# Moving one layer norm from VectorE to ScalarE and GpSimd, and putting products of high parts first

**Trace summary.** The page is one execution under the profiler, slowest core; times in us unless marked ns, Lnnn a source line. Parts: engine busy times, 40 slices in busy tenths (PEclk is TensorE's granted clock), DMA queues, the critical chain, the costliest instruction groups (busy, mean ns, idle before and its releaser), DMA issues.

```text
span 806.4 us, 13743 instructions
## 1 busy us (share of the span) xinstructions
PE 776.2 (96%) x4866; PEld 629.3 (78%) x4866; DVE 652.4 (81%) x1330; ACT 518.5 (64%) x959; POOL 264.9 (33%) x182
## 2 busy tenths in 40 slices
PE   8999999999999999999999999999999999999987
PEld 7987787878878787887878787787878777777766
DVE  5567897979889797988889797988979789778662
ACT  5554947568494856759495766948486584848340
POOL 2223324342333334332424334143243423324120
PEclk9999999999999999999999999999999999999999
DMA  9885667575757676575856667575766655736011
GB/s 351 286 305 217 202 226 223 181 223 161 238 179 238 186 216 221 162 241 172 245 173 231 206 181 237 159 222 185 240 197 208 211 168 198 248 108 194 1 27 53
DMA packets 63588, 159.65 MB, mean 198 GB/s; under 512 B 22305, under 2 KB 22817, under 8 KB 63521
## 3 DMA queue, kind: packets, MB, share of 16 engines
q1 hardware_dynamic: 62480, 158.10, 61.1%
q10 hardware_dynamic: 1040, 0.69, 0.3%
HBM read 154.57 MB, written 4.19 MB: 197 GB/s over the span
## 4 chain that ended last, share of the span: by engine, by line
PE 82%; DVE 9%; ACT 5%; issue 2%; DMA 1%; POOL 0%; DVEq 0%; SPq 0%
PE bank_self L313 7%; PE bank_self L315 7%; PE bank_self L314 7%; PE bank_scores L343 7%; PE bank_scores L340 7%; PE bank_scores L341 7%; PE bank_cross_out L366 6%; PE bank_cross_out L369 6%; PE bank_cross_out L367 6%; PE bank_self L306 4%; PE bank_transposed L306 4%; PE bank_scores L306 3%; PE bank_self L430 2%; PE bank_self L380 2%; PE bank_self L424 2%
## 5 line engine op out<-in xcount | busy, mean ns | idle before, releaser
L524 ACT ACTIVATE ctx_high<-ctx_raw 128x1024 fp32r<-128x1024 f32 x256 | 268.5, 1081 | 34.3 <-PE bank_scores L343 20.9
L905 POOL TENSOR_TENSOR ctx_low<-ctx_raw,ctx_high 128x1024 fp32r<-128x1024 f32 x64 | 162.9, 2546 | 316.2 <-ACT ctx_high L524 316.1
L679 DVE TENSOR_TENSOR ctx_low<-ctx_raw,ctx_high 128x1024 fp32r<-128x1024 f32 x192 | 237.9, 1249 | 13.8 <-ACT ctx_high L524 13.6
L366 PE MATMUL bank_cross_out<-ctx_high,cross_probT_high 128*128 128x512 f32 x256 | 109.3, 427 | 10.2 <-DVE cross_probT_low L727 10.0
L340 PE MATMUL bank_scores<-ctx_high,cross_qT_high 128*128 128x512 f32 x256 | 107.5, 420 | 0.0
L369 PE MATMUL bank_cross_out<-ctx_low,cross_probT_high 128*128 128x512 f32 x256 | 101.0, 395 | 0.0
L367 PE MATMUL bank_cross_out<-ctx_high,cross_probT_low 128*128 128x512 f32 x256 | 100.4, 392 | 0.0
L343 PE MATMUL bank_scores<-ctx_low,cross_qT_high 128*128 128x512 f32 x256 | 100.4, 392 | 0.0
L341 PE MATMUL bank_scores<-ctx_high,cross_qT_low 128*128 128x512 f32 x256 | 100.0, 390 | 0.0
L313 PE MATMUL bank_self<-wqkv_high,tokensT_high 128*128 128x512 f32 x192 | 76.4, 398 | 0.5 <-DVE tokensT_low L763 0.5
L606 ACT ACTIVATE self_scores<-bank_self,self_max 128x128 f32<-128x128 f32 x256 | 73.4, 422 | 2.5 <-DVE self_max L790 2.5
(11 more groups left out here) (132 smaller groups left out, 1530.6 us busy)
## 6 DMA issues: line engine op xcount, KB each, us to landing
ctx_raw<-ctxT SPq DMA_DIRECT2D x128, 512.0 KB, 4.0
ctx_raw<-ctxN SPq DMA_DIRECT2D x128, 512.0 KB, 4.4
ctx_raw<-wdT SPq DMA_DIRECT2D x12, 512.0 KB, 5.5
x_in<-x SPq DMA_DIRECT2D x16, 256.0 KB, 5.4
expert_A<-expA SPq DMA_DIRECT2D x31, 128.0 KB, 3.2
expert_B<-expB SPq DMA_DIRECT2D x31, 128.0 KB, 3.0
out<-x_normed_third SPq DMA_DIRECT2D x15, 256.0 KB, 5.3
ctx_raw<-wc SPq DMA_DIRECT2D x2, 512.0 KB, 6.6
```

The costliest lines, as they stand in the source:

```text
L366: eng.matmul(bank_o[:, :], ph, vh, start=g == 0 and tile == 0, stop=False)
L524: eng.activation(hi[:, n % SPLIT, :], raw[:, slot, :], ACT.Copy).then_inc(ctx_high, 1)
L679: eng.tensor_tensor(lo[:, n % SPLIT, :], raw[:, C_PLACE[n] % RAW, :], f32(hi[:, n % SPLIT, :]), ALU.subtract).then_inc(low_dve, 1)
L905: eng.tensor_tensor(lo[:, n % SPLIT, :], raw[:, C_PLACE[n] % RAW, :], f32(hi[:, n % SPLIT, :]), ALU.subtract).then_inc(low_pool, 1)
```

**Old kernel.**

| | before |
|---|---|
| median of 3 runs | 809.1 us |
| profiled execution, its own time | 808.47 us |
| its span | 806.4 us |
| granted clock of TensorE, mean | 0.998 of full |
| TensorE busy | 776.2 us (96%) |
| VectorE busy | 652.4 us (81%) |
| ScalarE busy | 518.5 us (64%) |
| GpSimd busy | 264.9 us (33%) |
| chain that ended last | TensorE 82%, VectorE 9%, ScalarE 5%, issue 2%, DMA 1% |
| first value product, line 366 | 256 of mean 427 ns, 10.2 us idle before them |
| second value product, line 367 | 256 of mean 392 ns, no idle time before them |
| first score product, line 340 | 256 of mean 420 ns, no idle time before them |

**Computes.**

```python
x = x + xattn(layernorm(x), ctx)       # softmax(h @ ctx.T) @ ctx, ctx is 2048 x 512 per batch
x = x + attn(layernorm(x), ...)        # 16 heads, low-rank q, k, v, rotary halves, causal; then @ Wc
x = x + ffn(layernorm(x), Wr, A, Bw)   # two of 8 experts of rank 64, chosen by the first token
# layernorm: (x - mean) / sqrt(var + 1e-5)
```

**Patch.**

- The normalization of the first layer norm, x minus mean times inverse root on VectorE, becomes an activation on ScalarE with scale = inverse root and bias = -mean times inverse root. GpSimd makes the bias, in one more operation behind the inverse root. The step z leaves VectorE's list and enters ScalarE's, behind the copy of the batch's last transposed chunk of probabilities.
- In score pieces, value pieces and projections, the products of high parts come first, and the wait for a low part stands only ahead of the first product that reads it. The number of products is the same.
- In self attention, three of the four mask products go ahead of the wait for the keys' copy, and all four ahead of that for the queries'.

```diff
@@ tables (FIRST and LAST change alike)
 ROUND = {
-    "act": "gHrvHHHqkHuHEETExxTmxHmHETxHmmTHQHyHHHnHHfr",
-    "dve": "aLGLgMrQrivLMmLLeMNsTszLsThsLhcTcLhThcclLyLRXLoMnfL",
+    "act": "gHrvHHHqkHuHEETExxTmxHmHETxHmmTzHQHyHHHnHHfr",
+    "dve": "aLGLgMrQrivLMmLLeMNsTsLsThsLhcTcLhThcclLyLRXLoMnfL",
@@ TensorE, project
                 for c in range(KD):
-                    sh, sl = t_hi[:, c * P:(c + 1) * P], t_lo[:, c * P:(c + 1) * P]
-                    wh, wl = w_high[:, c, col:col + D], w_low[:, c, col:col + D]
-                    eng.matmul(bank[:, :], sh, wh, start=c == 0, stop=False)
-                    eng.matmul(bank[:, :], sh, wl, start=False, stop=False)
-                    last = eng.matmul(bank[:, :], sl, wh, start=False, stop=c == KD - 1)
+                    high = t_hi[:, c * P:(c + 1) * P]
+                    eng.matmul(bank[:, :], high, w_high[:, c, col:col + D], start=c == 0, stop=False)
+                    eng.matmul(bank[:, :], high, w_low[:, c, col:col + D], start=False, stop=False)
+                go.wait_ge(tok_low, lows)
+                for c in range(KD):
+                    last = eng.matmul(bank[:, :], t_lo[:, c * P:(c + 1) * P], w_high[:, c, col:col + D], start=False,
+                                      stop=c == KD - 1)
@@ TensorE, score_piece
-                    go.wait_ge(q_low, b + 1)
+                    go.wait_ge(q_high, b + 1)
...
+                go.wait_ge(ctx_high, n + 1)
                 for j in range(2):
-                    kk = 2 * half + j
...
-                    go.wait_ge(ctx_high, n + 1)
-                    eng.matmul(bank, qh, th, start=kk == 0, stop=False)
-                    eng.matmul(bank, ql, th, start=False, stop=False)
-                    go.wait_ge(*low_of(n))
-                    last = eng.matmul(bank, qh, tl, start=False, stop=kk == 3)
+                    eng.matmul(bank, of_q(q1_hi, j), part(hi, j), start=half == 0 and j == 0, stop=False)
+                go.wait_ge(q_low, b + 1)
+                for j in range(2):
+                    eng.matmul(bank, of_q(q1_lo, j), part(hi, j), start=False, stop=False)
+                go.wait_ge(*low_of(n))
+                for j in range(2):
+                    last = eng.matmul(bank, of_q(q1_hi, j), part(lo, j), start=False, stop=half == 1 and j == 1)
@@ TensorE, value_piece
-                if half == 0:
-                    go.wait_ge(probT_low, 4 * b + g + 1)
-                    if b and g == 0:
-                        go.wait_ge(crossed, b)
+                go.wait_ge(probT_high, 4 * b + g + 1)
+                if b and g == 0:
+                    go.wait_ge(crossed, b)
+                go.wait_ge(ctx_high, n + 1)
                 for u in range(2):
-                    tile = 2 * half + u
...
-                    go.wait_ge(ctx_high, n + 1)
-                    eng.matmul(bank_o[:, :], ph, vh, start=g == 0 and tile == 0, stop=False)
-                    eng.matmul(bank_o[:, :], pl, vh, start=False, stop=False)
-                    go.wait_ge(*low_of(n))
-                    last = eng.matmul(bank_o[:, :], ph, vl, start=False, stop=g == NCH - 1 and tile == 3)
+                    eng.matmul(bank_o[:, :], of_p(pT_hi, u), part(hi, u), start=i == 0 and u == 0, stop=False)
+                go.wait_ge(*low_of(n))
+                for u in range(2):
+                    eng.matmul(bank_o[:, :], of_p(pT_hi, u), part(lo, u), start=False, stop=False)
+                go.wait_ge(probT_low, 4 * b + g + 1)
+                for u in range(2):
+                    last = eng.matmul(bank_o[:, :], of_p(pT_lo, u), part(hi, u), start=False,
+                                      stop=i == NPT - 1 and u == 1)
@@ TensorE, project_in (project_out alike)
-                    go.wait_ge(tok_low, 2 * b + 1)
+                    go.wait_ge(tok_high, 2 * b + 1)
@@ TensorE, self_scores
-                go.wait_ge(kT_ready, b + 1)
-                go.wait_ge(qT_ready, b + 1)
...
-                for j in range(4):
+                for j in (1, 2, 3, 0):
+                    if j == 0:
+                        go.wait_ge(kT_ready, b + 1)
                     eng.matmul(bank_b[j][:, :].rearrange("p (g t) -> p g t", g=HG), ident_b[:, :],
                                mask_b[:, :].unsqueeze(1).to_broadcast([P, HG, T]), start=True, stop=False)
+                go.wait_ge(qT_ready, b + 1)
@@ ScalarE (the function leaves VectorE)
+            def first_norm(b):
+                go.wait_ge(rstd_first, b + 1)
+                if b:
+                    go.wait_ge(q_turned, b)
+                eng.activation(xn1[:, :], x_in[:, b % 2, :], ACT.Identity, bias=st[:, 0, 12:13],
+                               scale=st[:, 0, 11:12]).then_inc(normed_first, 1)
@@ GpSimd, first_root
-                inverse_root(0, var_first, b, rstd_first)
+                s = st[:, 0, :]
+                go.wait_ge(powm_set, 1)
+                go.wait_ge(var_first, b + 1)
+                eng.tensor_tensor(s[:, 11:12], s[:, 10:11], powm[:, :], ALU.pow).then_inc(root_first, 1)
+                go.wait_ge(root_first, b + 1)
+                eng.tensor_scalar(s[:, 12:13], s[:, 8:9], s[:, 11:12], -1.0, ALU.mult, ALU.mult).then_inc(rstd_first, 1)
```

More of the change, by code:

```diff
@@ L45 @@
           "mrSeSsTTVttVVvtT",
-    "act": "HHHQHHWHWHWHHWEWEEHHWTWHTEWHWWHHWHWTWTHHWQHHHnHHHrrvqkHHHuHHEETxxmETEmxHTHxHTm",
-    "dve": "QzLLlLLbWMWLWMLMWLMNWLWTWLWQzLRWWTLWLWTWTLLWlXnLaLLrrMMQLvLMLMNssTsszhLThcLTLLThhcccL",
+    "act": "HHzHQHHWHWHWHHWEWEEHHWTWHTEWHWWHHWHWTWTHHzWQHHHnHHHrrvqkHHHuHHEETxxmETEmxHTHxHTm",
+    "dve": "QLLlLLbWMWLWMLMWLMNWLWTWLWQLRWWTLWLWTWTLLWlXnLaLLrrMMQLvLMLMNssTsshLThcLTLLThhcccL",
     "pool": "1LLL1LL2Lrrv1",
@@ L68 @@
           "tvtVQvVtvVvVySSoSnSfpgppSSSSmrreTsTTVtVtTVvtvVtvVVvVyVonDpprfpgrsDDttvmvttDvveyDoDDDfgDDDDDme",
[L69 to L74, removed]
+    "act": "HgrHvHqHkHuHEETxExTmEHTmHxxHmTmzHQHyHHHnHfHHHrgrHvHkuqHHEETETxxmHExmTHxHTmmHzHQyHHHHHnfHrHrgHvHu"
+           "qkHHEETExTxmEHTxmHxTmHzmQHHyHHHnHHfrrHgvHqHHuHkHEETExxTmxHTmmxEHmHzTQHHyHHHHHnHfHrgHrvHHqkuEHETx"
+           "xxmTHHEHmTEmTxHmHzHQyHHHnHHfHHrgHrvqHHEkEETuETxHxHHmTxmTzmQxmHHHHynHHfrHrgHHvHuHHEkqTEHEETxxHmmT"
+           "xxmHTHmynrrqfvkuxxmgmxxmmyfgA",
+    "dve": "LGaMLgLrLriMQmLveMNssTsLsThLLhTRchTcLhcclLLXynLMoafLQGMLLgirMrLvMNmeLTsTsLsLLhTsThhRlcchccLLyXML"
+           "nofaGgLLLrrMvLMiMmNeLTsssLLTshhLcchTLhTRccyXnaorfGrvgsssshihcmchhcceyofGgime",
     "pool": "L1vLL23Lrr+vL1LL23+Lrr1vLLL23rLr1+LvLL23r+rLL1vLL23r+rLLv1LL23r+LrvL1LL231+rLrLvLL23+rLrLvL23r+r"
@@ L227, in perceiver @@
         rstd_third, roped, v_low = sem("rstd_third"), sem("roped"), sem("v_low")
-        ones_set = sem("ones_set")
+        ones_set, root_first = sem("ones_set"), sem("root_first")
         def f32(ap):
@@ L239, in perceiver @@
         low_of = lambda n: (low_dve, low_count(n, "d")) if LOW_BY[n % NPB] == "d" else (low_pool, low_count(n, "p"))
+        parts = lambda b: [slice(0, D)] if b < NB - 1 else [slice(0, D // 2), slice(D // 2, D)]
         out_bank = lambda b: bank_s[0] if b >= WIDE else bank_b[2]
         expert_bank = lambda b: bank_s[1] if b >= WIDE else bank_b[3]
-        parts = lambda b: [slice(0, D)] if b < NB - 1 else [slice(0, D // 2), slice(D // 2, D)]
         every_fourth = lambda ap, j: ap.rearrange("p (g j d) -> p g j d", g=HG, j=4)[:, :, j, :]
@@ L307, in transpose4, with project @@
                 return last
-            def project(bank, w_high, w_low, col):
+            def project(bank, w_high, w_low, col, lows):
                 for c in range(KD):
-                    sh, sl = t_hi[:, c * P:(c + 1) * P], t_lo[:, c * P:(c + 1) * P]
-                    wh, wl = w_high[:, c, col:col + D], w_low[:, c, col:col + D]
-                    eng.matmul(bank[:, :], sh, wh, start=c == 0, stop=False)
-                    eng.matmul(bank[:, :], sh, wl, start=False, stop=False)
-                    last = eng.matmul(bank[:, :], sl, wh, start=False, stop=c == KD - 1)
+                    high = t_hi[:, c * P:(c + 1) * P]
[5 more added lines that the diff above has]
+                                      stop=c == KD - 1)
                 return last
@@ L334, in score_piece @@
                         go.wait_ge(probT_low, 4 * b)
+                part = lambda t, j: t[:, s, j * 512:(j + 1) * 512]
+                of_q = lambda q, j: q[:, (2 * half + j) * P:(2 * half + j + 1) * P]
+                go.wait_ge(ctx_high, n + 1)
                 for j in range(2):
-                    kk = 2 * half + j
-                    th, tl = hi[:, s, j * 512:(j + 1) * 512], lo[:, s, j * 512:(j + 1) * 512]
-                    qh, ql = (q[:, kk * P:(kk + 1) * P] for q in (q1_hi, q1_lo))
-                    go.wait_ge(ctx_high, n + 1)
-                    eng.matmul(bank, qh, th, start=kk == 0, stop=False)
-                    eng.matmul(bank, ql, th, start=False, stop=False)
-                    go.wait_ge(*low_of(n))
-                    last = eng.matmul(bank, qh, tl, start=False, stop=kk == 3)
```

(34 more changed lines are left out.)

**Estimate beforehand.** TensorE, 96% busy, was taken to bound the kernel, so only its waits could be won: 8.4 us at value products plus 1 to 2 us, near 10 us, less 1.5 us, gave 800.5 us, range 795.5 to 806.

**Effect.** The edit hardly moved the run time (+0.23%).

The kernel after took 811.12 us in the median (809.1 to 812.55, 20 runs), the kernel before 808.93 us (806.96 to 811.47, 20 runs). The ratio is 1.0023, with a 95% interval of 1.0014 to 1.0033: slower by a quarter of one per cent, where 800.5 us were forecast. The profiled execution after has a span of 809.3 us, before of 806.4 us.

A forecast was written before the change was run, and what follows sets the result against it.

The forecast's parts named there:

- The wait of the first value products for the low part of the transposed probabilities: First value product of a chunk: TensorE's largest wait, 10.0 us in 12 waits; the product would start some 0.7 us earlier.
- The waits for the key copy and for the low tokens: TensorE's small waits: 0.7 us for key copies and 0.5 us for low tokens.
- Four products, of 0.23 us each: Value products put ahead of the low part's: 4 x 0.23 = 0.92 us would cover VectorE's 0.70 us.
- The 1 to 2 us forecast for projections and masks: Eight products ahead of the low tokens in projections, masks ahead of the key copy: together 1 to 2 us more gain.
- twelve times 0.7 us is 8.4 us: First value products of the chunks: twelve starts, each some 0.7 us earlier, gain 8.4 us.
- 1.5 us for waits that TensorE, being earlier, would meet: Taken off the sum of near 10 us, because an earlier TensorE meets some next wait earlier.
- less loaded: VectorE, losing 16 x 0.54 us, and ScalarE, getting about 0.6 us a batch, were both called less loaded than TensorE.
- The term that was left out: the moved normalization: First layer norm, moved from VectorE to ScalarE: query transposes stand several TensorE steps behind, so counted as nothing either way.
- 0.6 us a batch: ScalarE's added time for the moved normalization, about 0.6 us a batch, taken from its 512-column copy.
- The way to the other side: ScalarE's new step waits for GpSimd's bias or delays context pieces: a microsecond or so per batch, 16 batches, near 813 us.

The follow-up runs named there:

- products only with both relieved: New order of products alone, plus one exponential of 512 columns for four of 128 and VectorE's maxima over 32 of 128 columns, against the kernel before: 810.66 us.

**Why the prediction was wrong.**

**The main cause.** The new order of products does take TensorE's wait ahead of the first value product away, and in the steady part it is worth nothing all the same, because that wait ran beside a chain that is as long. ScalarE and VectorE start on a batch's cross and self probabilities at the same transposes, ahead of the wait. ScalarE is then busy 13.59 of 13.60 us, and TensorE needs its exponentials of the self attention scores, and VectorE's low parts made from them, a few steps later. TensorE gets to these steps 0.73 us earlier and waits there instead: with the new order of products alone 0.42 us of a batch's 0.74 us come back ahead of steps that need ScalarE's exponentials or stand right behind them, and 0.32 us ahead of one that needs VectorE's low part. A batch (on the mean of the six from the fourth on) takes 46.23 us before, 46.21 us with the new order of products alone, and 46.23 us after the whole change. With ScalarE's exponentials and VectorE's maxima both made shorter, the same new order is worth 0.73 us a batch (47.01 against 47.74 us) and 10.7 us in all (810.66 against 821.39 us). With only the exponentials made shorter (two instructions for four), and the normalization on VectorE, it was worth 0.15 us a batch, and TensorE then waited for VectorE's low part. The other half of the change, the normalization on ScalarE, costs 5.5 us (814.14 against 808.67 us, alone; 4 to 5 us between runs of like granted clock), and the new order wins 2.9 us (805.75 against 808.67 us, alone). Their sum, 2.6 us, is near the measured loss of 2.2 us.

**What was right.** The wait of the first value products for the low part of the transposed probabilities was 10.0 us in 12 waits, and it went. The start of the value product moved by 0.73 us in each steady batch, where 0.7 us was forecast. The waits for the key copy and for the low tokens went too. Four products, of 0.23 us each, do cover VectorE's 0.70 us: the products that read the low part have no idle time before them. The 1 to 2 us forecast for projections and masks came too: 0.73 us at each of two projections of the last batches, where no other work covered the wait. They are half of the 2.9 us that the new order wins.

**The step that failed: "twelve times 0.7 us is 8.4 us".** It counted 0.7 us for each of the twelve waits ahead of a first value product. The sum carried a local gain to the end of the kernel and took off only 1.5 us for waits that TensorE, being earlier, would meet. Measured with the new order of products alone, the steps that hold the wait fell by 7.4 us, and the transposes of self probabilities and the value pieces, with the waits behind them, grew by 5.2 and 1.5 us; the 1.5 us would be some 2.4 us (an estimate), but for 0.9 us that value pieces lost to a lower granted clock at 50 us in the trace of before. So nearly all of it has to be taken off. One look at the stretch behind the wait would have warned: there ScalarE was busy 13.31 of 13.60 us already in the kernel before, though its share of the page is 64%. The forecast called it less loaded.

**The term that was left out: the moved normalization.** It was counted as nothing either way, because both engines seemed to have room. It costs 5.5 us alone, and none of it in the steady part (46.25 us a batch). The trace of the kernel after and that of the new order alone, which differ only by it and have the same clock at the start, lie 6.2 us apart in their spans, and 5.8 us of that are in six steps: 2.03 us at the second batch's query, where ScalarE first waits for context pieces to land and normalizes only then; 0.49, 0.81 and 0.41 us at the queries of three late batches; and 1.79 and 0.31 us behind a context subtraction of VectorE that took 3.41 us instead of 1.22 us (below). The trace of the normalization alone, against before, shows 0.76 us at the first of these, where ScalarE found its context pieces landed (it waited 1.0 us for two of them in the trace of the kernel after), then 0.52, 0.56, 0.42 and 1.95 us. ScalarE also needs longer for the step: this is the row of the tile in the kernel after, where VectorE took 537/540/546 ns.

```profile
L537 ACT ACTIVATE x_normed_first<-x_in,stats x16: 798/984/995, 8.3 to 704.0; 128x512 f32<-128x512 f32 x16
```

0.6 us a batch was the forecast's figure, from a copy of the same 512 columns. The Trainium skill, in "ScalarE: Activation LUTs" under "What ACT_TABLE_LOAD costs", says that each per-partition scale or bias operand adds some 93 ns to an activation. The row agrees in direction: with two such operands the shortest took 798 ns, and copies of 512 columns some 600 ns. A part of the 984 ns overlaps with the next instruction: from its start to that one's start it is 0.70 us in a steady batch (425.16 to 425.86 us), where VectorE's was 0.45 us.

**The way to the other side** that the forecast gave was ScalarE's fixed order and the bias made late, a microsecond in each of the 16 batches, 813 us. The order of ScalarE's list was indeed what cost, and the time was near, but the place was wrong: the steady batches paid nothing, and a few at the start and the end paid 0.4 to 2.1 us each. That 811.12 us is near 813 us is luck, then: the sixteen times one microsecond never came, and a gain of 2.9 us, not one of 8.5 us, stood against the loss. Putting the step earlier in four batches took three of these waits away, and the kernel took 810.44 us against 811.12, which is no difference that these runs can tell. How the cost divides into place and work was not settled.

**What to carry to other kernels.**

Before you count a wait of the busiest engine as gain, follow the other engines from the event that started the wait to the next place where the busiest engine needs them, and read their busy time in that stretch and not on the page: an engine at 64% of the span was at 98% there. If their work starts ahead of the wait you remove, the wait is only moved. With fixed lists on several engines, a step moved to another engine costs at the batches that are not like the others, at the start and the end; read those one by one. And when two halves of a change go together, time each alone: here one won 2.9 us and the other lost 5.5. Compare such small differences at like granted clock: a stretch of 3.4 us at half of it, in one trace and not in the other, made 1.6 us.

**What the runs showed that was not expected.**

**A little less work on one engine cost some 1 us a batch** (0.8 to 1.6 us). With shorter exponentials every kernel got slower, by 4 to 16 us. The timeline of VectorE and then of GpSimd, in the kernel of products only with both relieved (start, us, what):

```profile
426.50 0.29 DVE L815 TENSOR_TENSOR y<-y,self_sum_inverse 128x128 f32<-128x128 f32 x1
426.71 3.42 DVE L683 TENSOR_TENSOR ctx_low<-ctx_raw,ctx_high 128x1024 fp32r<-128x1024 f32 x1
```

```profile
426.56 2.49 POOL L909 TENSOR_TENSOR ctx_low<-ctx_raw,ctx_high 128x1024 fp32r<-128x1024 f32 x1 [8.59 <-ACT ctx_high L531]
```

GpSimd's subtraction, with both inputs in SBUF, starts 0.15 us ahead of VectorE's of the same kind, and VectorE's takes 3.42 us where 1.22 us is usual: 2.2 us more, about what GpSimd's has left to run. Started the other way round, GpSimd's piece takes 3.04 us in place of 2.40 us and VectorE's its usual 1.22 us, which is how they met in the kernel before. ScalarE's shorter work released GpSimd's piece early enough to be first. The kernel after has one such meeting that the kernel with the products alone has not. Its VectorE row is two pieces in 4.54 us, where 2.35 us is usual; the second piece starts at 712.78 us, behind GpSimd's at 712.70 us, and takes 3.41 us:

```profile
711.64 4.54 DVE L693 TENSOR_TENSOR ctx_low<-ctx_raw,ctx_high 128x1024 fp32r<-128x1024 f32 x2
```

```profile
712.70 2.40 POOL L913 TENSOR_TENSOR ctx_low<-ctx_raw,ctx_high 128x1024 fp32r<-128x1024 f32 x1 [8.78 <-ACT ctx_high L531]
```

The Trainium skill, in "SBUF — State Buffer" under "Who interferes with whom", says that a VectorE instruction with two SBUF inputs and a GpSimd instruction that reads SBUF exclude each other, and that the one that starts second blocks until the first is done. The traces agree: 3.42 us and 3.41 us, in place of 1.22 us, for the VectorE piece that started second, and 3.04 us in place of 2.40 us where GpSimd's did.

**TensorE's busy time hid short waits.** After the change TensorE is busy 779.3 us against 776.2 us, with the same products and the same 0.23 us between them. Over the six steady batches TensorE's listed waits fall from 5.4 us (the low parts of the probabilities) to 2.1 us (1.1 us for exponentials and 1.0 us for high parts), while the batches take as long. The step times show the rest: waits of up to 0.3 us lie within the modelled end of the product before. Only the time from start to start counts them.
